# Weighted sums of x in a three-stage transformer layer: which operand of the matmul stays in TensorE

## The diff under test

For a batch, the 18 weights of 128 nodes are now the stationary operand and all 192 columns of x move: eight matmuls into an 18 x 192 block of the same PSUM tensor, all behind the fourth y product of the step before. VectorE copies the block to SBUF, behind the spread of the softmax (`etr`). Where the second block of matmuls stood, between the transposes, two TensorE transposes bring the sums back to columns on partitions, to the place from which they were read.

```diff
+                us = sb("u_sums", [18, C])
...
+                        def copy_sums(n):
+                            dve.wait_ge(s["uas"], n + 2)
+                            wait(dve, s["q"], n)
+                            nc.vector.tensor_copy(us[:, :], p_s[0:18, P:P + C]).then_inc(s["uasc"], 1)
+
...
                             nc.vector.tensor_copy(etr[:, :, :, :].rearrange("p h t f -> p (h t) f"),
                                                   et[:, :].unsqueeze(2).broadcast_to([T, T, F])).then_inc(s["etr"], 1)
+                            if not (isinstance(i, int) and i == B - 1):
+                                copy_sums(i + 1)
                             lr_low(p, 1)
...
+                        copy_sums(0)
                         batch_steps(dve, step)
...
-                        def u_products(n, par, h):
+                        def u_products(n, par):
...
+                            wait(pe, s["uasc"], n + 1)
                             for t in range(NT):
-                                last = nc.tensor.matmul(p_s[0:HC, 64 * h:64 * h + 18], xf[:, par, t, h * HC:(h + 1) * HC],
-                                                        ua[:, t, :], start=(t == 0), stop=(t == NT - 1))
-                            if h == 1:
-                                last.then_inc(s["q"], 1)
+                                last = nc.tensor.matmul(p_s[0:18, P:P + C], ua[:, t, :], xf[:, par, t, :],
+                                                        start=(t == 0), stop=(t == NT - 1))
+                            last.then_inc(s["uas"], 1)
+
+                        def u_columns(i):
+                            pe.wait_ge(s["uasc"], i + 2)
+                            wait(pe, s["qt"], 2 * i)
+                            for h in range(2):
+                                last = nc.tensor.transpose(p_s[0:HC, 64 * h:64 * h + 18], us[:, h * HC:(h + 1) * HC], ident[0:18, 0:18])
+                            last.then_inc(s["q"], 1)
...
                                 transposes(i, par, 0)
                                 transposes(i, par, 1)
-                                u_products(i, par, 1)
+                                u_columns(i)
                                 transposes(i, par, 2)
                                 transposes(i, par, 3)
...
                             if following is not None:
                                 pe.wait_ge(s_x[pp], 16 * (d + par) + 16)
-                                pe.wait_ge(s["qt"], 2 * i + 2)
-                            u_products(following, pp, 0)
+                            u_products(following, pp)
```

More of the change, by code:

```diff
@@ L815, in _ @@
                         pe.wait_ge(s_x[0], 16)
-                        u_products(0, 0, 0)
+                        u_products(0, 0)
                         batch_steps(pe, step)
```

## What the kernel has to compute

```python
x = layernorm_over_nodes(x)                       # (b, n, t, f), per batch
lhs_t = einsum('bnft,n->btf', xp, U1) @ U2        # xp is x with f ahead of t
rhs_t = einsum('f,bnft->bnt', U3, xp)
prod_t = einsum('btn,bnu->btu', lhs_t, rhs_t)
E = softmax(einsum('tu,buv->btv', Ve, sigmoid(prod_t + be)), axis=1)
x_tat = einsum('bnft,btu->bnfu', xp, E)
# then spatial attention, graph convolution (relu), residual, feed-forward
```

## The kernel as it stood

| | |
|---|---|
| median of 3 runs | 3064.24 us (3061.65 to 3065.83) |
| profiled execution, its own time | 3066.3 us |
| its span in the trace | 3064.5 us |
| PE busy | 2843.2 us (93%) |
| DVE busy | 2060.8 us (67%) |
| ACT busy | 1485.5 us (48%) |
| POOL busy | 1772.5 us (58%) |
| PE busy, 60 to 430 us (first stage) | 324.92 us of 370 |
| granted TensorE clock there | 0.86 |

### Its profile

One profiled execution on the slowest core, in us unless ns is written; L12 is line 12 of the kernel. 1 busy time (PEld: TensorE's weight loads), 2 busy tenths in 40 slices (PEclk: granted clock), 3 DMA queues, 4 the chain that ended last, 5 costly groups with the idle time before them and its releaser, 6 DMA issues. The chain is left out here.

```text
span 3064.5 us, 62195 instructions
## 1 busy us (share of the span) xinstructions
PE 2843.2 (93%) x21448; PEld 1920.8 (63%) x21448; DVE 2060.8 (67%) x3348; ACT 1485.5 (48%) x2064; POOL 1772.5 (58%) x1548
## 2 busy tenths in 40 slices
PE   6888986999999999999999999999999999978999
PEld 4656663667666666666676666666666766654665
DVE  4776774767676766667676767666676767669662
ACT  3665653555454555545454545555454555533221
POOL 2233223667676666666676657666666766644543
PEclk9888988999999999999999999999999999988999
DMA  4444545554455454545545554545445454344331
GB/s 154 156 146 146 173 153 176 178 161 144 154 150 162 137 170 123 173 142 160 161 138 157 154 160 140 163 131 173 149 152 161 136 166 147 117 130 113 109 108 52
DMA packets 571757, 450.20 MB, mean 147 GB/s; under 512 B 25046, under 2 KB 514646, under 8 KB 571422
## 3 DMA queue, kind: packets, MB, share of 16 engines
q1 hardware_dynamic: 569102, 437.20, 46.3%
q0 software_dynamic: 2320, 8.76, 0.8%
HBM read 376.67 MB, written 69.21 MB: 145 GB/s over the span
## 5 line engine op out<-in xcount | busy, mean ns | idle before, releaser
L1298 PE MATMUL p_l<-vt_split,sig 128*128 128x512 f16 x5376 | 1260.2, 388 | 88.7 <-POOL sig L987 82.2
L1298 PEld LDWEIGHTS p_l<-vt_split,sig 128*128 128x128 f16 x5376 | 523.2, 100 | 691.5 <-issue 151.0
L987 POOL TENSOR_TENSOR sig<-z,sig 128x512 f16<-128x512 f32 x384 | 533.7, 1411 | 666.8 <-ACT sig L1185 652.0
L1320 PE MATMUL p_d<-y_split,p_split 128*128 128x192 f16 x9216 | 794.8, 246 | 6.9 <-DVE p_split L1062 6.8
L1320 PEld LDWEIGHTS p_d<-y_split,p_split 128*128 128x128 f16 x9216 | 765.9, 98 | 24.2 <-DVE p_split L1062 8.1
L1058 DVE SCALAR_TENSOR_TENSOR p_k<-cheb_tile,fac,p_c 128x1024 f32<-128x1024 f32 x384 | 478.8, 1275 | 320.5 <-PE p_c L1307 319.2
L1195 ACT ACTIVATE p_split<-p_k 128x1024 f16<-128x1024 f32 x384 | 404.6, 1055 | 341.3 <-DVE p_k L1058 332.7
L1062 DVE TENSOR_TENSOR p_split<-p_k,p_split 128x1024 f16<-128x1024 f32 x384 | 556.1, 1448 | 3.0 <-ACT p_split L1195 1.7
L1173 ACT ACTIVATE z<-z 128x1024 f32<-128x1024 f32 x128 | 134.3, 1050 | 467.3 <-DVE z L1049 467.3
L1738 PE MATMUL p_o<-z_split,w_split 128*128 128x384 f16 x1536 | 259.5, 327 | 0.0
L1185 ACT ACTIVATE sig<-z 128x512 f16<-128x512 f32 x384 | 219.0, 616 | 9.8 <-POOL z L998 2.1
(11 more groups left out here) (218 smaller groups left out, 3302.6 us busy)
## 6 DMA issues: line engine op xcount, KB each, us to landing
cheb_tile<-in_cheb SPq DMA_DIRECT2D x384, 512.0 KB, 4.8
bs_tile<-in_bs SPq DMA_DIRECT2D x128, 512.0 KB, 3.4
y_scratch<-yt SPq DMA_DIRECT2D x128, 288.0 KB, 2.1
y_split<-y_scratch SPq DMA_DIRECT2D x128, 288.0 KB, 5.0
xf<-in_x SPq DMA_DIRECT2D x16, 768.0 KB, 6.0
cheb_rows<-in_cheb SPq DMA_DIRECT2D x24, 512.0 KB, 4.6
x_res<-in_x SPq DMA_DIRECT2D x128, 96.0 KB, 2.1
x_scratch<-hold SPq DMA_DIRECT2D x128, 96.0 KB, 2.2
```

The source lines that it names most:

```text
L987: nc.gpsimd.tensor_tensor(sig[:, par, f, 1], src, sig[:, par, f, 0], ALU.subtract).then_inc(s_lo, 1)
L1298: last = nc.tensor.matmul(p_l[:, bank], sig[:, par, f, w, t * P:(t + 1) * P], vt[:, v, x, t], start=(start and t == 0 and w == 0 and x == ...
L1320: last = nc.tensor.matmul(p_d[:, j % 2, 0:C], pkx[:, w, k, t], yx[:, bp, t, m, k * C:(k + 1) * C], start=(t == 0 and k == 0 and w == 0 and ...
```

## Timing with the edit

Run time stayed within half a per cent, up by 0.44%.

The changed kernel takes 3073.77 us (median of six runs, 3072.47 to 3079.73); the kernel before, timed beside it, 3061.35 us (3054.62 to 3065.83). The ratio of the mean times is 1.0044, with a 95% interval of 1.003 to 1.0058: slower by 0.44%, or by 12.4 us if the medians are compared. The two profiled executions lie closer together, with spans of 3064.5 and 3071.7 us, since the one of before was among its slower runs (3066.3 us).

The account below looks back on a forecast made before the run. The prediction took in-order TensorE as the spine of each of the first stage's 16 batch steps. Terms of +16, +3 and -7 us made +12 us, giving 3076 us, range 3059 to 3092.

Parts of the forecast that it names:

- The wide block costs 1.1 us more per step, carried whole, +16 us: Behind the fourth y product: 16 wide records take 2.6 us, 1.1 us more before attention chain; 15 steps make +16 us.
- Fewer weight columns save little, since loads already overlap: In the wide block's matmuls: fewer weight columns save little time, as loads already overlap; no size given.
- In nine steps the removed block turns into waiting: Between the transposes: in 9 steps the low-rank product waited for VectorE's kl anyway, 11.8 us in all; gain becomes waiting.
- In the other six steps 1.2 us each come back, -7 us: Between the transposes: 1.46 us leave, about 0.25 us come; six steps return about 1.2 us each, -7 us.
- The copy costs +3 us on the chain to `kl`: On VectorE: the new copy, estimated at 0.3 us, delays the chain to kl in the nine waiting steps, +3 us.
- The sum of +12 us: Over the first stage: the terms +16, +3 and -7 us sum to +12 us.
- The strongest way to the other side, a block worth more than 1.46 us at half clock: Between the transposes: removal worth 1.5 to 2 us in most steps, kernel about 3056 us; chance of faster 0.18.

## Review

### Why the prediction was right

The main cause: the block of matmuls behind the fourth y product grew from 1.39 to 2.71 us per step, at a place where from the second step on TensorE never waits and the attention chain starts right behind, and TensorE paid the growth whole, 17.1 us over the 15 steps of the trace. The block that left the place between the transposes gave little back, since TensorE waits there in most steps anyway. Two experiments show it. With the same wide block put between the transposes, and all else of the change kept, the kernel took 3052.3 us instead of 3073.8 us, and was faster than the kernel before, which took 3063.7 us beside it. With half of the block left out where it stood, 16.3 us came back by the medians; the block itself got 16.9 us shorter.

- **The wide block costs 1.1 us more per step, carried whole, +16 us: right, slightly small.** It measured +1.32 us per step, and 17.1 us over the stage. The price of a record was taken from fp32 matmuls of 384 and of 18 columns as 160 ns; it was 169 ns.
- **Fewer weight columns save little, since loads already overlap: right for the wide form, not for the narrow one.** Sixteen narrow records pass in 1.39 us, 87 ns each, although only 18 columns move. With 32 of them in a row, weight loads were busy for 2.77 of 2.80 us, and through a wide block for 1.54 of 2.80 us: the old form was paced by its loads. The Trainium skill, page "TensorE: Matmul & The Clock Gate", section "LDWEIGHTS (loading the stationary operand)", says that a load's time goes by its columns; for 96 columns its rule gives an estimate of 80 ns, and the trace is near it with 87 ns at full clock. Turning the operands did not shorten the pair of blocks: 2.78 us became 2.71 us.
- **In nine steps the removed block turns into waiting: right, in eight.** In eight steps in a row the time from `replicate` to the low-rank product was the same before and after, to 0.01 us. TensorE's wait for ScalarE's copies of the transposes grew from 7.2 to 19.4 us between 60 and 430 us. The wait that grew is this one, and not the one for VectorE's `kl` (an operand of the low-rank product), which the prediction named: that one went from 11.8 to 9.6 us.
- **In the other six steps 1.2 us each come back, -7 us: the size about right, the pattern not.** From `replicate` to the low-rank product 97.1 us became 92.0 us over the 15 steps, -5.1 us with the copy's wait in it: four steps gave back 6.5 us, three lost 1.5 us. Another 5.8 us came from the low-rank and the first y products. The low-rank product took 2.75 us, its time at full clock, in six steps instead of three, and mostly 4.5 to 5.3 us in the others; the prediction had not counted the clock.
- **The copy costs +3 us on the chain to `kl`: wrong.** The copy measured 0.34 us, as estimated, but it first delayed `lrt`, an evacuation for which the transposes wait (+3.4 us there), and even that was not what bound: with the copy moved behind that evacuation the kernel took 3075.1 us, the same, since TensorE then waited longer for ScalarE.
- **The sum of +12 us: right, with luck in it.** It was 12.4 us by the medians. The copy's 3 us were not there, the block was under-sized, and the clock gave back what was not counted. In the two traces the terms of the 15 steps sum to +8.0 us, so the split has an uncertainty of a few microseconds.
- **The strongest way to the other side, a block worth more than 1.46 us at half clock: it was there, in too few steps.** In five steps of the kernel before the block between the transposes took 2.64 us. In three of them the time from `replicate` to the low-rank product stayed at 7.77 us when it went, as the waits behind it took up what it left; in the first and the last step 1.7 and 2.9 us came back.

What stays open: why the clock falls in some steps and not in others. With both narrow blocks behind the fourth y product it fell in ten of thirteen steps without any idle time of TensorE since the block began, and no run took that further.

### What to carry to other kernels

Before moving work of an in-order engine, look at both places: what the engine waits for right behind the old one, and whether it ever waits behind the new one. Work that fills a wait costs little, and the same microsecond on the path is paid in full, here in nearly every step. When one idle place is too small for the work, ask whether the work can belong to another iteration: the sums of the next batch fitted into the wait of this one, and with wide matmuls in that wait the product behind it ran at full clock in every step.

### What the runs showed of the hardware

- The clock fell behind work as well as behind waiting. Behind a wait of 2.85 us the granted clock was 0.50. After 32 back-to-back fp32 matmul records of 18 columns (PE busy 2.80 of 2.80 us) the granted clock of the next 9.7 us was 0.65, with PE busy 9.70 us of them, and so or nearly so in ten of thirteen steps; after 16 records of 192 columns, as long in time, it stayed 1.00. The two levels, 0.50 and 1.00 of full speed (1.2 and 2.4 GHz), are all that steady stretches show. The Trainium skill, page "TensorE: Matmul & The Clock Gate", Part 1, says that a monitor sets the clock by how busy the engine has been; the two levels agree, but in that run being busy by the profile did not hold the clock up.
- With wide matmuls in a wait, the product behind it ran at full clock: the low-rank product took 2.75 or 2.76 us in all 14 steps of the trace that had such a block, also where the wide block in front of it had run partly at the low clock (granted 0.71 from its start to the product, 1.00 in the product). In the changed kernel, where that wait was empty, it took 4.76 to 5.30 us in eight steps.
- At full clock an fp32 matmul with 192 moving columns passes as two records of 169 ns, and one with 96 stationary and 18 moving columns as two of 87 ns: more than ten times the columns for less than twice the time.
